# The last attention unit's heads and denominators sent inside SBUF, with the inversion put before the norm

**Profiler page.** One profiled execution on the slowest core, in us unless ns is written; L12 is line 12 of the kernel. 1 busy time (PEld: TensorE's weight loads), 2 busy tenths in 40 slices (PEclk: granted clock), 3 DMA queues, 4 the chain that ended last, 5 costly groups with the idle time before them and its releaser, 6 DMA issues.

```text
span 899.5 us, 12968 instructions
## 1 busy us (share of the span) xinstructions
PE 765.1 (85%) x4028; PEld 339.4 (38%) x4028; DVE 702.6 (78%) x1113; ACT 533.2 (59%) x760; POOL 419.6 (47%) x539
## 2 busy tenths in 40 slices
PE   6369999999999999988799991977876978799883
PEld 3212222222222222236478871422533635356322
DVE  4589999999999999744821112887999999998667
ACT  3227878778777787672433330784764656363664
POOL 3625733333333333101676774107996969881000
PEclk9659999999999999997899996885998989999996
DMA  5631121222222124203013324035353444530131
GB/s 134 197 126 52 52 58 54 57 57 58 55 53 57 54 58 98 58 11 109 1 52 106 99 89 124 2 96 189 118 201 115 155 160 141 207 121 1 47 94 47
DMA packets 56576, 80.15 MB, mean 89 GB/s; under 512 B 18805, under 2 KB 34601, under 8 KB 56521
## 3 DMA queue, kind: packets, MB, share of 16 engines
q1 hardware_dynamic: 43906, 64.60, 23.4%
q0 software_dynamic: 9728, 11.59, 4.7%
q10 hardware_dynamic: 2886, 3.25, 1.1%
HBM read 63.56 MB, written 12.45 MB: 85 GB/s over the span
## 4 chain that ended last, share of the span: by engine, by line
PE 55%; DVE 16%; POOL 11%; issue 10%; ACT 4%; DMA 3%; SPq 1%; ACTq 0%; DVEq 0%; POOLq 0%
PE pair L1688 13%; PE pair L1613 13%; PE pair L1607 9%; DVE arena L1453 5%; POOL arena L787 4%; PE pair L1803 3%; POOL picked_d L734 3%; DVE arena L1459 3%; PE pair L1815 2%; POOL arena L719 1%; DVE arena L1197 1%; PE pair L1951 1%; PE pair L1748 1%; PE pair L1635 1%; DVE ln_stats L306 1%
## 5 line engine op out<-in xcount | busy, mean ns | idle before, releaser
L1197 DVE TENSOR_REDUCE arena<-pair 128x1 f32<-128x512 f32 x512 | 327.0, 685 | 19.9 <-PE pair L1609 15.6
L846 ACT ACTIVATE arena<-pair 128x1024 f32<-128x1024 f32 x256 | 248.2, 1021 | 88.9 <-PE pair L1613 88.9
L787 POOL TENSOR_TENSOR arena<-arena 128x1024 f32<-128x1024 f32 x64 | 149.4, 2361 | 68.4 <-DVE arena L1444 39.3
L1453 DVE TENSOR_TENSOR_SCAN arena<-pair,arena 128x1024 f32<-128x1024 f32 x64 | 144.0, 2273 | 0.6 <-POOL arena L787 0.4
L1688 PE MATMUL pair<-arena 128*32 128x512 f32 x1024 | 138.1, 611 | 0.6 <-ACT arena L846 0.6
L1613 PE MATMUL pair<-arena 99*128 99x512 bf16 x512 | 135.9, 388 | 2.2 <-DMA arena<-arena 2.0
L1607 PE MATMUL pair<-arena 64*128 64x512 bf16 x256 | 103.2, 403 | 21.5 <-DVE arena L1197 11.8
L1023 ACT ACTIVATE pair<-arena,alog 128x1024 f32<-128x1024 f32 x64 | 72.5, 1134 | 61.2 <-DVE arena L1453 61.1
L1609 PE MATMUL pair<-arena 64*128 64x512 bf16 x256 | 103.3, 404 | 0.0
L1951 PE MATMUL pair<-arena,ident 128*128 128x512 f32 x176 | 91.2, 644 | 10.1 <-DVE arena L1465 7.8
L613 POOL TENSOR_TENSOR arena<-arena 128x8 bf16<-128x8 f32 x32 | 6.3, 198 | 186.1 <-DVE arena L1200 186.1
(11 more groups left out here) (284 smaller groups left out, 1062.7 us busy)
## 6 DMA issues: line engine op xcount, KB each, us to landing
arena<-b_rows_d SPq DMA_DIRECT2D x64, 512.0 KB, 4.0
arena<-in_L_ffn_w SPq DMA_DIRECT2D x16, 256.0 KB, 3.2
arena<-q_parts_d SPq DMA_DIRECT2D x32, 96.0 KB
arena<-q_parts_d POOLq DMA_DIRECT2D x32, 96.0 KB, 2.3
arena<-k_parts_d SPq DMA_DIRECT2D x32, 96.0 KB
arena<-xT SPq DMA_DIRECT2D x12, 256.0 KB
head_out_d<-arena SPq DMA_DIRECT2D x126, 18.0 KB
picked_d<-zero ACTq DMA_DIRECT2D x4, 512.0 KB
```

The costliest lines, as they stand in the source:

```text
L787: g.tensor_tensor(dBu[:, k % HRING, :], du[:, q, :], Bs[:, k % HRING, :], ALU.mult)\
L846: sc.activation(probs[:, kt % NPROB, :], st_pair[kt % 2][:, :], ACT.Exp, scale=SCALE)\
L1197: v.reduce_max(mx[:, mslot, n // 2, n % 2:n % 2 + 1], ring_bank[item % 3], AX).then_inc(s_("ring_read"), 1)
L1453: v.tensor_tensor_scan(hh[:, k % HRING, :], dA_pair[k % 2][:, :], dBu[:, k % HRING, :], 0.0, ALU.mult, ALU.add)\
```

**Starting point.**

| what | value |
| --- | --- |
| time, median of 3 runs | 902.75 us (901.41 to 903.96) |
| profiled execution, its own time | 901.1 us |
| its span | 899.5 us |
| TensorE busy, share of the span | 765.1 us, 85% |
| last copy of a product to `pvs` ends | 400.41 us |
| VectorE begins to add the last denominators | 406.42 us, after 3.02 us idle for a transfer from `head_out_d` |
| VectorE begins to add the last heads' parities | 409.85 us, after 1.22 us idle for a transfer from `head_out_d` |
| granted TensorE clock, 399.8 to 407.8 us | 1.00 |
| granted TensorE clock, 407.8 to 418.4 us | 0.50 to 0.53 |
| granted TensorE clock, 418.4 to 423.2 us | 1.00 |

**Reference program.**

```python
x = L0_attn_x                                   # (2, 1024, 128)
attn = softmax(q @ k.T * scale)                 # per batch entry b and head, 16 heads of 8
out = attn @ v                                  # heads side by side again: (2, 1024, 128)
x = layernorm(x + holo_linear(out, basis_o, phase_o, amp_o))
logits = x.reshape(-1, 128) @ router_w          # top-2 routing to 8 experts follows
```

**Modification.** Unit 31's groups no longer pass through DRAM. The sync engine's queue loads the other 15 heads' denominators (now in eight transfers, one for each parity and quarter) and the last three of the other heads' outputs from DRAM before the last copy to `pvs`; then eight transfers within SBUF bring unit 31's parts into `den` and `o_par`, two of them (the second parity's denominators) issued by ScalarE. On VectorE the inversion leaves `normalise` and is put ahead of `ln_end` of the first two quarters. On TensorE `spread_recip(1)` comes before `x1_T(0)`, `logits(0)` after `project(3)`, and eight `stay_awake` matmuls are gone.

```diff
--- before.py
+++ after.py
@@ -300,6 +300,19 @@
                 S[name] = sem(name)
             return S[name]
 
+        def send_dens(eng, par):
+            for qh in range(2):
+                at = 64 * par + 32 * qh + HD
+                row = 64 + 2 * qh * HEADS + HEADS - 1
+                eng.dma_start(den[row:row + HEADS + 1:HEADS, par, :], pvs[at:at + 1, 1, :].rearrange("p (k c) -> p k c", k=2))\
+                    .then_inc(s_("den_loaded1"), 16)
+
+        def send_heads(eng, par):
+            for qh in range(2):
+                at = 64 * par + 32 * qh
+                eng.dma_start(o_par[(HEADS - 1) * HD:HEADS * HD, par, L + qh * CH:L + (qh + 1) * CH], pvs[at:at + HD, 1, :])\
+                    .then_inc(s_("o_loaded1"), 16)
+
         def ln_start(dve, v, ch, t0, n):
 
             for t in range(t0, t0 + n):
@@ -435,11 +448,14 @@
                                   ap=[[2 * (HD + 1) * L, n], [L, HD], [1, L]])
                     sp.dma_start(o_par[row:row + n * HD, par, b * L:(b + 1) * L], src).then_inc(s_(loaded), 16)
 
-            def load_dens(b, loaded):
+            def load_dens(b, loaded, n=HEADS):
                 for par in range(2):
-                    src = bass.AP(tensor=head_out_d.tensor, offset=((b * HEADS * 2 + par) * (HD + 1) + HD) * L,
-                                  ap=[[L // 4, 4], [2 * (HD + 1) * L, HEADS], [1, L // 4]])
-                    sp.dma_start(den[64 * b:64 * b + 64, par, :], src).then_inc(s_(loaded), 16)
+                    for at in range(0, 4, 4 if n == HEADS else 1):
+                        quarters = 4 if n == HEADS else 1
+                        src = bass.AP(tensor=head_out_d.tensor, offset=((b * HEADS * 2 + par) * (HD + 1) + HD) * L + at * (L // 4),
+                                      ap=[[L // 4, quarters], [2 * (HD + 1) * L, n], [1, L // 4]])
+                        row = 64 * b + HEADS * at
+                        sp.dma_start(den[row:row + (64 if n == HEADS else n), par, :], src).then_inc(s_(loaded), 16)
 
             def store_head(u, s, pars=range(2)):
 
@@ -468,10 +484,17 @@
                     load_unit(u + 3, (s + 3) % 4)
                 if not (first and s == 0):
                     store_head(u - 1, (s - 1) % 2)
-                if not (last and s == 3):
+                if last and s == 3:
+                    for parity in range(2):
+                        sp.wait_ge(s_(f"head_stored{parity}"), 4 * 16 * (UNITS // 2 - parity) + 16)
+                    load_dens(1, "den_loaded1", HEADS - 1)
+                    load_heads(UNITS - 4, 3, "o_loaded1")
+                    sp.wait_ge(s_("pv_copied"), UNITS + 1)
+                    send_dens(sp, 0)
+                    for par in range(2):
+                        send_heads(sp, par)
+                else:
                     load_max(u + 1, (s + 1) % 4, (s + 1) % 2)
-                else:
-                    store_head(u, s % 2, range(1))
                 if last and s == 1:
 
                     for parity in range(2):
@@ -489,10 +512,6 @@
             load_heads(0, HEADS, "o_loaded0")
             for s in range(4):
                 unit(UNITS // 4 - 1, s, True)
-            for s in range(2):
-                sp.wait_ge(s_(f"head_stored{s}"), 4 * 16 * UNITS // 2 + 16)
-            load_dens(1, "den_loaded1")
-            load_heads(UNITS - 4, 4, "o_loaded1")
 
             def load_w1(e):
                 sp.dma_start(w1r[:, e % 2, :], a["L0_ffn_w1"][e]).then_inc(s_(f"w1_loaded{e % 2}"), 16)
@@ -861,10 +880,7 @@
                 sc.copy(pvs[:, s % 2, :], pv_bank).then_inc(s_("pv_copied"), 1)
                 if last and s == 3:
                     act.wait_ge(s_("pv_copied"), UNITS + 1)
-                    for qh in range(2):
-                        dst = bass.AP(tensor=head_out_d.tensor, offset=(u * 2 + 1) * (HD + 1) * L + qh * CH,
-                                      ap=[[L, HD + 1], [1, CH]])
-                        act.dma_start(dst, pvs[64 + 32 * qh:64 + 32 * qh + HD + 1, 1, :]).then_inc(s_("head_stored1"), 16)
+                    send_dens(act, 1)
 
             with act.Fori(0, UNITS // 4 - 1) as i:
                 for s in range(4):
@@ -1203,13 +1219,16 @@
             reduce_pass(0, 0, 0)
             reduce_pass(1, 1, ITEMS)
 
-            def normalise(b, dens, spread_banks):
-
-                rows, sl = slice(64 * b, 64 * b + 64), slice(b * L, (b + 1) * L)
-                dve.wait_ge(s_(dens), (4, 2)[b] * 16)
+            def invert(b, dens):
+
+                rows = slice(64 * b, 64 * b + 64)
+                dve.wait_ge(s_(dens), (4, 8 + 4)[b] * 16)
                 ch(v.tensor_tensor(den[rows, 0, :], den[rows, 0, :], den[rows, 1, :], ALU.add))
                 v.reciprocal(den[rows, 1, :], den[rows, 0, :]).then_inc(s_("recip_ready"), 1)
-                dve.wait_ge(s_(f"o_loaded{b}"), 4 * 16)
+
+            def normalise(b, spread_banks):
+                sl = slice(b * L, (b + 1) * L)
+                dve.wait_ge(s_(f"o_loaded{b}"), (4, 4 + 4)[b] * 16)
                 ch(v.tensor_tensor(o_par[:, 0, sl], o_par[:, 0, sl], o_par[:, 1, sl], ALU.add))
                 for h in range(2):
                     c = 2 * b + h
@@ -1233,7 +1252,8 @@
                     reduce_pass(u + 2, s % 2, ITEMS * (u + 2))
                 elif s == 2:
                     turn_max(u + 1)
-                    normalise(0, "o_loaded0", bank[1:3])
+                    invert(0, "o_loaded0")
+                    normalise(0, bank[1:3])
                 else:
                     project(0, bank[0:2])
 
@@ -1242,9 +1262,10 @@
                     unit(i, s, i == UNITS // 4 - 1)
 
 
+            invert(1, "den_loaded1")
             for gi in range(2):
                 ln_end(dve, v, ch, 4 * gi, 4, gi + 1)
-            normalise(1, "den_loaded1", bank[5:7])
+            normalise(1, bank[5:7])
             project(1, (bank[7], bank[5]))
             ln_end(dve, v, ch, 8, 4, 3)
             ln_late(dve, v, ch, 12, 4, 4)
@@ -1718,14 +1739,12 @@
             pe.wait_ge(s_("ffn_loaded"), 5 * 16)
             pe.wait_ge(s_("pv_copied"), UNITS + 1)
             stay_awake(14, bank[6])
+            spread_recip(1, bank[5:7])
             x1_T(0)
             x1_T(1)
-            logits(0)
-            stay_awake(6, bank[6])
-            spread_recip(1, bank[5:7])
-            stay_awake(2, bank[7])
             project(2, bank[7])
             project(3, bank[5])
+            logits(0)
             logits(1)
             stay_awake(8, bank[6])
             x1_T(2)
```

**Predicted.** The prediction took one chain, from storing unit 31's denominators through inversion and spreading to projection, to bind the attention's end. Gaining 5 us and giving one back, it summed 902.75 - 4.2 = 898.5 us, 8 times in 10 between 896.0 and 901.6.

**Effect.** The kernel now needs 0.59% less time.

Sixteen runs of each kernel gave a median of 896.41 us (892.72 to 900.99) after the change and 901.24 us (898.51 to 904.75) before it. The ratio is 0.9941, with a 95% interval of 0.9927 to 0.9956. So the kernel became faster by 0.59% of 901.24 us, 5.3 us, with bounds of 4.0 and 6.6 us; the two medians lie 4.8 us apart. The profiled execution took 897.67 us with a span of 896.0 us, which is 1.3 us above its median; the profiled execution of the kernel before (901.1 us) lies at its median.

A forecast was written before the change was run, and what follows sets the result against it.

The forecast's parts named there:

- The first step that failed: Between last copy (400.41 us) and third quarter's residual add (416.83), one chain from store to projection binds; other engines mostly wait.
- spreads at once: TensorE spreads the inverse on arrival instead of at 410.34 us, taking 1.92 to 3.78 us, ending by 409.3.
- The transfers' own times: Without the store and its wait before the loads at 402.55 us, denominators complete near 403.3, inverse near 405.5, formerly 408.63.
- The early loads: Other heads' loads fit into nine microseconds of the sync queue: ten issues at 0.65 us each, by two that took 1.29.
- The price of the new order: First half's norm follows inversion: ScalarE's scalings run 405.9 to 409.1 us, turning ends near 410, third quarter's projection near 411.7.
- The microsecond given back: Of 5 us gained on the path, one is lost to late sends, and fillers and logits before the second turning, at low clock.
- The way it might have ended slower: TensorE, idle two microseconds before spreading, drops to 0.50 clock earlier; low stretches hit router and shared expert, costing about 5 us: 904.5.
- The second step that failed: The sum for the whole kernel: start of 902.75 us less a gain of 4.2 gives 898.5 us.

**Why the prediction's times along the path came true, and why its account of the wait and its sum did not.**

**The main cause.** The kernel became faster (901.24 to 896.41 us, ratio 0.9941) because the stretch from the last copy of an attention product to the third quarter's residual add went from 17.01 us (18.09 in a second trace) to 12.16 us, and that took two changes at once: the transfers inside SBUF and the new order on TensorE and VectorE. With the transfers alone changed the kernel took 902.32 us (ratio 1.0008): the inverse of the denominators lay ready for 5.9 us while TensorE worked through logits and fillers (matmuls whose results nobody reads). With the order alone changed it took 899.58 us (ratio 0.9982): TensorE now waited for 4.86 us, for a store of 1.70 us and a load of 3.07 us through DRAM. Together they gave 5.3 us, where the parts alone add up to about 0.9. Two waits ran side by side and ended close together, and taking one away leaves the other.

**The first step that failed: what the kernel before waits for.** The prediction said that before the change one chain binds: store, load, add and invert the denominators, spread them, while the other engines mostly wait for it. The trace of before says otherwise. This is its chain of waits up to the spreading:

```profile
403.15 3.19 ACT xres L336 x8
...
406.39 0.66 PE pair L1708 x4
407.04 0.87 PE pair L1714 x8
407.92 2.49 PE pair L1635 x6
410.41 3.71 PE pair L1643 x8
```

The binding work is the first half's norm on ScalarE, then on TensorE the turning of `x`, eight logits and six fillers; of the transfers only the 0.7 us in which ScalarE issues its two stores are on this chain, ahead of these rows; the store's landing and the load from DRAM are not. The inverse was ready at 408.63 us and lay unused for 1.7 us until 410.34, in the second trace of before for 2.9 us. The run with the transfers alone shows the price of the error: 902.32 us, nothing gained. The new order, the eight fillers fewer among it, was as necessary as the transfers, and the prediction counted it only as "spreads at once". It put the numbers of the new path together rightly all the same, since it counted from the end of the inversion on and not from what had held TensorE before.

**The transfers' own times: right.** The forecast had the denominators complete near 403.3 us and the inverse near 405.5. The trace has the add at 403.27 and the end of the inversion at 405.48. The early loads fitted more easily than forecast: ten issues at 0.65 us were reckoned, the eight small ones took 3.46 us together and the two large ones 1.56, and the sync queue was done at 398.70 us, 1.7 us before the copy's end. The DMA step behind ScalarE's second send took 2.03 us. The Trainium skill, page "DMA: Bandwidth & Descriptors", section on the anatomy of one DMA, states a fixed cost of about 2.0 us for a DMA of the GpSimd path, most of it the receipt from the target memory. No DMA of that path is among these transfers, so no run here tests that figure; the 2.03 us for a send of 2 KB are near it in size.

**The price of the new order: right.** The forecast let the first half's norm start behind the inversion, with scalings from 405.9 to 409.1 us and a residual add near 411.7. They ran from 405.92 to 409.11, and the add came at 412.02. These scalings, and not the spreading, are on the chain there. With the norm put ahead of the inversion again the kernel took 897.40 us (ratio 0.9959), and its interval overlaps the change's; whether the inversion's place matters stays open.

**The microsecond given back: right in size up to the router, in part by another way.** The forecast took 5 us at the residual add and gave one back to late sends, fillers and logits at a low clock. The first two traces have 4.8 us at the add and 3.7 at the router's first copy. The sends were not late. The logits and eight fillers stand between projection and last turning; at a granted clock of 0.50 the fillers took 3.6 us, and the turning started at 420.12 us although ScalarE's last scaling had ended at 418.30. Before, they took 1.9 us at 1.00 and ended ahead of the scalings. Without them the kernel took 898.75 us: the turning came 1.8 us sooner, but the sixteen logits behind it took 3.42 instead of 1.85 us.

**The way it might have ended slower: did not happen.** The forecast feared that TensorE, idle before the spreading, would get its low clock earlier. It was idle for 1.76 us and kept 1.00 to about 407.9 us, 8.1 us after the copy's start, as in the first trace of before. What did change is where the low stretch ended: it held through the fillers up to about 421.6 us, where before the clock was back at 1.00 from 418.4. The time given for this case, 904.5 us, does not follow from its own terms either: 898.5 and 5 make 903.5.

**The second step that failed: the sum 902.75 - 4.2 = 898.5 us, in both its terms.** The start was a median of three runs; over sixteen runs the same kernel has 901.24, 1.5 us less. Of the 2.1 us between the forecast and the measured 896.41 this is the larger part, and seen from 901.24 the number 898.5 stands for a gain of only 2.7 us. The gain of 4.2 us was mis-sized too: by the medians it is 4.8 us and by the ratio 5.3 (4.0 to 6.6). As far as the traces go the 4.2 is near: against the mean of the two traces of each kernel 4.3 us are gained from the copy to the end of the span. That this agrees so well is partly luck, for the single trace of before that the forecast used differs from the second by 1.9 us over that stretch (499.68 and 501.58 us).

What the sum has no term for is the clock over the kernel as a whole. The executions of one kernel are the faster the higher their mean granted clock: of 33 runs of the kernel before, the eight at 0.917 took 901.3 to 904.4 us and the two at 0.924 took 899.8 and 899.9. The mean over these 33 runs is 0.920, over the sixteen of the changed kernel 0.923. With about 0.5 us for each 0.001, the slope over the 33 runs, I estimate that some 1.5 of the 5.3 us go with the higher clock. The two traced executions of the changed kernel do not show it, since both had 0.920 and took 897.67 and 898.06 us, more than its median. With the order alone changed the mean was 0.923 as well, with the transfers alone 0.920, with the last fillers taken out 0.920. These sets of runs were not all taken together, and why the clock is higher stays open.

**What to carry to other kernels.**

When two waits end at one point, here a transfer and an engine's queue of other work, price both before touching either: shortening one alone moved nothing (ratio 1.0008) or little (0.9982), both together 0.59%. If data lies ready and unused in the trace of before, here for 1.7 us, its transfer is not what binds. Move what waits for the late data to the head of the engine's queue, and let everything that does not need that data be loaded beforehand. Where a gain is half a per cent, take the start from more than three runs and the stage from more than one trace: the same stretch of the same kernel differed by a microsecond. Compare the mean granted clock of the traced execution with that of the other runs before the trace is taken as typical.

**What the runs showed of the hardware that was not expected.**

- The same instructions of TensorE, VectorE and ScalarE up to the last copy put that copy anywhere from 396.30 to 400.18 us in eight traces. Two of them were compared in the ten microseconds from 366 us: at a mean granted clock of 1.00 TensorE issued 64 matmuls, at 0.83 it issued 52. In every trace TensorE falls between 400 and 410 us from the upper of its two levels (2.4 GHz) to the lower (1.2 GHz), and where this happens differs from run to run of one program. The Trainium skill, page "TensorE: Matmul & The Clock Gate", part 1, says of the matmuls at a kernel's start that the number of slow ones varies from run to run of one kernel. The traces agree for the middle of a kernel, with 1.04 and 1.72 us for the same eight logits of the kernel before.
- Filler matmuls whose results nobody reads stood on the chain for 3.4 us, and taking them out gained nothing (898.75 us against 896.41). They do not secure the clock either: in one trace they ran at 1.00, and the clock was at 0.50 again for the logits 4.5 us behind them.
- A send of denominators within SBUF costs its queue 0.64 us on the sync engine and 0.73 us on ScalarE, more than the sync queue's 0.43 us for each of the small loads of denominators from DRAM and ScalarE's 0.37 us for each of its two stores before. So ScalarE's two sends held its first square root back: its table load started at 401.97 instead of 401.21 us.
